# One Trainium2 kernel for attention and routed experts: new order on GpSimd, stores by GpSimd, two additions in PSUM, six row buffers, a moved group tail and filler matmuls

## The diff under test

GpSimd's step in the attention stage runs normalise, gather, features and one addition, where it ran normalise, features, combine, gather; `stack` has two buffers. Two additions to the projected output are made by TensorE, with identity matmuls into the same bank of PSUM. The head slots of some side tasks move, and the transfer of the second half of the shift rows comes a step later, at its start. In the block stage the stores are issued by GpSimd, SyncE only loads, and there are six row and weight buffers and three result buffers. In the group stage the loads of x are issued a step earlier, the transposes of the second norm and the two parts of the row (`high_part`, `low_part`) come a step later, the scales take one power where they took two, `take_q` goes from VectorE to ScalarE, and TensorE does 21 matmuls a step whose result nobody reads (`keep_warm`). Parts of the diff that rename or repeat are left out.

```diff
-PE_AT = dict(half1=0, out=3, merge=5, half0=8, project=11, v=2, shift0=6, x=9, qk=11, shift1=14)
-DVE_AT = dict(half1=1, statistics=0, out=4, shift0=5, half0=9, shift1=12)
-ACT_AT = dict(copy_out=2, v=3, merged=6, shift0=7, x=10, features=12, output=13, shift1=15)
+PE_AT = dict(half1=0, out=3, merge=6, half0=8, project=11, v=2, shift0=7, x=10, qk=12, shift1=15)
+DVE_AT = dict(half1=0, out=2, shift0=4, half0=7, shift1=12, statistics=1)
+ACT_AT = dict(shift1=0, copy_out=2, v=3, merged=7, shift0=8, x=10, output=12, features=13)
...
-XBUFS = 3
+XBUFS, YBUFS = 6, 3
...
-        y_sb = [sb(f"y{k}", [P, SUBS, E]) for k in range(2)]
+        y_sb = [sb(f"y{k}", [P, SUBS, E]) for k in range(YBUFS)]
...
+        ysel = [xa[p][:].rearrange("p (k s) e -> p k s e", k=TOPK) for p in range(2)]
...
-            def features_stack(n):
+            def features_stack(n, p):
 
                 pool.wait_ge(s_feat, n + 1)
-                if positive(n):
-                    pool.wait_ge(s_half_ps[1], n)
+                if positive(n - 1):
+                    pool.wait_ge(s_half_ps[1], n - 1)
...
                                    ALU.mult).then_inc(s_pool, 1)
                 pool.wait_ge(s_pool, own.next())
-                pool.tensor_copy(parts[:, :, 0:FEAT], feat[:].rearrange(flat)).then_inc(s_pool, 1)
+                pool.tensor_copy(parts[p][:, :, 0:FEAT], feat[:].rearrange(flat)).then_inc(s_pool, 1)
                 pool.wait_ge(s_pool, own.next())
                 for a in range(2):
-                    pool.tensor_copy(slots[:, a, :, 1 + a, :], slots[:, a, :, 0, :])
+                    pool.tensor_copy(slots[p][:, a, :, 1 + a, :], slots[p][:, a, :, 0, :])
                 for a in range(2):
-                    ins = pool.tensor_tensor(slots[:, a, :, 2 - a, :], feat[:, a], slots[:, a, :, 0, :],
+                    ins = pool.tensor_tensor(slots[p][:, a, :, 2 - a, :], feat[:, a], slots[p][:, a, :, 0, :],
                                              ALU.subtract)
                 ins.then_inc(s_stack, 1)
...
                 if positive(n):
                     pool.wait_ge(s_gxb, n)
-                pool.tensor_tensor(gt[:], var, epsilon[:], ALU.add).then_inc(s_pool, 1)
-                pool.wait_ge(s_pool, own.next())
-                pool.tensor_tensor(gr1[:], gt[:], minus_half[:], ALU.pow)
+                pool.tensor_tensor(gt[:, 0], var, epsilon[:], ALU.add)
+                pool.tensor_scalar(gt[:, 1], var, 1.0 + EPS, EPS * EPS, ALU.mult, ALU.add)
                 pool.tensor_scalar(gneg[:], gmv[:, :, 0], -1.0, None, ALU.mult).then_inc(s_pool, 1)
                 pool.wait_ge(s_pool, own.next())
-                pool.tensor_tensor(gt[:], gr1[:], gr1[:], ALU.mult)
-                pool.tensor_tensor(gb1[:], gneg[:], gr1[:], ALU.mult).then_inc(s_pool, 1)
-                pool.wait_ge(s_pool, own.next())
-                pool.tensor_tensor(gt[:], gt[:], var, ALU.mult).then_inc(s_pool, 1)
-                pool.wait_ge(s_pool, own.next())
-                pool.tensor_tensor(gt[:], gt[:], epsilon[:], ALU.add).then_inc(s_pool, 1)
-                pool.wait_ge(s_pool, own.next())
-                pool.tensor_tensor(gr2[:], gt[:], minus_half[:], ALU.pow).then_inc(s_pool, 1)
-                pool.wait_ge(s_pool, own.next())
-                pool.tensor_tensor(gr12[:], gr1[:], gr2[:], ALU.mult)
-                pool.tensor_tensor(gb12[:], gb1[:], gr2[:], ALU.mult).then_inc(s_gr, 1)
+                pool.tensor_tensor(gr[:].rearrange("p a t -> p (a t)"), gt[:].rearrange("p a t -> p (a t)"),
+                                   minus_half[:], ALU.pow).then_inc(s_pool, 1)
+                pool.wait_ge(s_pool, own.next())
+                pool.tensor_tensor(gb[:, 0], gneg[:], gr[:, 0], ALU.mult)
+                pool.tensor_tensor(gb[:, 1], gneg[:], gr[:, 1], ALU.mult).then_inc(s_gr, 1)
 
...
             def group_step(g, p):
-                late, tail, head, norm = group_present(g)
+                late, tail, head, norm, ahead = group_present(g)
                 own.count = 0
                 pool.sem_clear(s_pool)
                 if norm:
                     scales(g + 2)
                 if late:
+                    low_part(g - 1, 1 - p)
                     scatter(g - 1, 1 - p, 0, 3)
                 if tail:
                     scales2(g)
...
                     scatter(g - 1, 1 - p, 3, COLS)
                 if tail:
                     add_x(g, p)
-                    low_part(g, p)
                 if isinstance(g, int) and g == -2:
                     masks()
                     attention_scales()
...
             def gather(n, p):
 
                 if isinstance(n, int) and n == 0:
-                    for k in range(2):
-                        pool.wait_ge(s_yd[k], 16 * BLOCKS // 2)
-                pool.wait_ge(s_based[p], n * 16 + (32 - 16 * p))
+                    for k in range(YBUFS):
+                        pool.wait_ge(s_yd[k], 16 * ((BLOCKS - k + YBUFS - 1) // YBUFS))
+                pool.wait_ge(s_placein[p], n * 8 + (16 - 8 * p))
                 if positive(n - 1):
-                    pool.wait_ge(s_comb, n - 1)
-                pool.tensor_tensor(spare[:], epsilon[0:1, 0:1], epsilon[0:1, 0:1], ALU.add)
+                    pool.wait_ge(s_pr_ps, n - 1)
+                pool.tensor_tensor(spare[:], epsilon[0:1, 0:1], epsilon[0:1, 0:1], ALU.add).then_inc(s_pool, 1)
+                pool.wait_ge(s_pool, own.next())
                 for k in range(TOPK):
                     for st in range(ST):
                         pool.indirect_dma_start(ysel[p][:, k, st, :].bitcast(U32), None, expert_out,
                                                 bass.IndirectOffsetOnAxis(place[p][:, st, k:k + 1], 0)
                                                 ).then_inc(s_sel[p], 16)
 
-            def combine(n, p):
-
-                pool.wait_ge(s_z, n + 1)
+            def add_selected(n, p):
                 pool.wait_ge(s_sel[p], n * 32 + (64 - 32 * p))
-                pool.tensor_tensor(base_t[p][:], base_t[p][:], ysel[p][:, 0], ALU.add).then_inc(s_pool, 1)
-                pool.wait_ge(s_pool, own.next())
-                pool.tensor_tensor(base_t[p][:], base_t[p][:], ysel[p][:, 1], ALU.add).then_inc(s_pool, 1)
-                pool.wait_ge(s_pool, own.next())
-                pool.tensor_tensor(z_out[p][:], z_out[p][:], base_t[p][:], ALU.add).then_inc(s_comb, 1)
+                pool.tensor_tensor(ysel[p][:, 0], ysel[p][:, 0], ysel[p][:, 1], ALU.add).then_inc(s_ysum, 1)
+
+            def store_blocks():
+
+                pool.wait_ge(s_table, 1)
+                for i in range(BLOCKS):
+                    at = pool.value_load(table[0:1, 0, i:i + 1], min_val=0, max_val=XROWS - BLK)
+                    pool.wait_ge(s_y, i + 1)
+                    pool.dma_start(expert_out[bass.ds(at, BLK), :].rearrange("(s p) e -> p s e", p=P),
+                                   y_sb[i % YBUFS][:].bitcast(U32)).then_inc(s_yd[i % YBUFS], 16)
 
             def step(b, p):
                 prev, cur, nxt, prep, norm = present(b)
...
                 pool.sem_clear(s_pool)
                 if norm:
                     normalise_x(b + 3, 1 - p)
-                    features_stack(b + 3)
-                if not (isinstance(b, int) and not 0 <= b - 2 < NB):
-                    combine(b - 2, p)
                 if cur:
                     gather(b, p)
+                if norm:
+                    features_stack(b + 3, 1 - p)
+                if cur:
+                    add_selected(b, p)
...
+            store_blocks()
             rest_steps(pool, step)
...
-            def project_out(b):
+            def project_out(b, p):
+
                 if isinstance(b, int) and b == 0:
                     pe.wait_ge(s_dma_wo, 16 * H)
                 pe.wait_ge(s_oa, b + 1)
+                pe.wait_ge(s_ysum, b + 1)
+                pe.wait_ge(s_based[p], b * 8 + (16 - 8 * p))
                 for st in range(ST):
-                    ins = mm(misc[0][:, st * P:(st + 1) * P], oT_all[:, st * P:(st + 1) * P], wo[:])
+                    to = misc[0][:, st * P:(st + 1) * P]
+                    mm(to, oT_all[:, st * P:(st + 1) * P], wo[:], stop=False)
+                    mm(to, ident[:], base_t[p][:, st], start=False, stop=False)
+                    ins = mm(to, ident[:], ysel[p][:, 0, st], start=False)
                 ins.then_inc(s_pr_ps, 1)
 
...
-                late, tail, head, norm = group_present(g)
+                late, tail, head, norm, ahead = group_present(g)
                 if head:
                     hn_transposes(g + 1)
+                if tail:
+                    keep_warm(3)
+                if head:
                     causal_q(g + 1)
                 if late:
-                    router_logits(g - 1)
+                    h2_transposes(g - 1)
                 if head:
                     causal_k(g + 1)
+                if late:
+                    router_logits(g - 1)
                 if tail:
```

(149 more changed lines are left out.)

26 lines of the change are left out of this document (8 added, 18 removed).

## The computation

```python
def _L0_attn_ref(x, Wq, Wk, Wv, Wo):          # over the 256 positions of one batch element, 16 heads of 8
    q, k, v = split_heads(x @ Wq), split_heads(x @ Wk), split_heads(x @ Wv)
    qc = q - q.mean(axis=-1, keepdims=True)
    kc = k - k.mean(axis=-1, keepdims=True)
    cov = jnp.einsum('bhsd,bhtd->bhst', qc, kc) / D
    var_comp = jnp.var(q, axis=-1, ddof=1)[..., :, None] * jnp.var(k, axis=-1, ddof=1)[..., None, :] / D
    attn = jax.nn.softmax(cov + var_comp, axis=-1)
    out = jnp.einsum('bhst,bhtd->bhsd', attn, v)
    return out.transpose(0, 2, 1, 3).reshape(b, s, e) @ Wo

def _L0_ffn_ref(x, ...):                      # causal attention over the 32 elements of axis 0, per position
    hn = layernorm(x, ln1_w, ln1_b)
    q, k, v = jnp.split(hn @ in_proj_w.T + in_proj_b, 3, axis=-1)   # 16 heads of 8
    probs = jax.nn.softmax(jnp.where(causal, q k^T / sqrt(8), -inf), axis=-1)
    x1 = x + (probs v) @ out_proj_w.T + out_proj_b
    hn2 = layernorm(x1, ln2_w, ln2_b)
    topw, topi = jax.lax.top_k(softmax(hn2 @ router_w.T), 2)        # 2 of 8 experts
    y = sum over the two experts of topw * (gelu(hn2 @ w1[e]) @ w2[e])   # width 256
    return x1 + y

xn = _layernorm(x)
return x + _L0_attn_ref(xn, ...) + _L0_ffn_ref(xn, ...)
```

## The kernel as it stood

| | |
|---|---|
| time, median of 3 | 1929.62 us |
| the profiled execution's own time | 1940.55 us |
| its span | 1938.8 us |
| busy: TensorE matmul, weight load | 1116.8 us (58%), 672.5 us (35%) |
| busy: VectorE, ScalarE, GpSimd | 806.5, 652.1, 738.4 us (42%, 34%, 38%) |
| mean granted TensorE clock | 0.709 of full speed |
| groups, blocks, batch elements: about | 60 to 470, 515 to 965, 975 to 1939 us |
| GpSimd busy from 520 to 920 us | 0.0 us |
| TensorE idle before L947, by a transfer of wrow | 207.8 us |

### Profiler output for the unedited kernel

How to read it: one execution, slowest core, us unless ns; L and a number is a source line. 1 busy time by engine, 2 the same in 40 slices (tenths; PEclk the granted TensorE clock), 3 DMA queues, 4 the chain that set the end, 5 groups by cost and what they waited for, 6 DMA issues and landing times.

```text
span 1938.8 us, 34233 instructions
## 1 busy us (share of the span) xinstructions
PE 1116.8 (58%) x11686; PEld 672.5 (35%) x11686; DVE 806.5 (42%) x2190; ACT 652.1 (34%) x1299; POOL 738.4 (38%) x1167
## 2 busy tenths in 40 slices
PE   2665666665355545554667556565656566565667
PEld 1444544443134334443433223232322222232332
DVE  3666666664311111111165444453535353444442
ACT  1455555552111111111144333342434343333434
POOL 2266566564400000000054454544444444545454
PEclk9867677776577776777777667676767676776766
DMA  6212222221622222222200010101010000001001
GB/s 124 67 39 52 52 52 53 54 50 25 103 66 66 66 74 73 66 67 79 66 19 21 20 26 15 28 14 28 14 28 17 25 22 19 24 17 28 15 26 37
DMA packets 153539, 84.20 MB, mean 43 GB/s; under 512 B 39936, under 2 KB 143232, under 8 KB 153472
## 3 DMA queue, kind: packets, MB, share of 16 engines
q1 hardware_dynamic: 145280, 66.47, 13.6%
q0 software_dynamic: 8192, 16.86, 3.3%
HBM read 49.02 MB, written 33.73 MB: 43 GB/s over the span
## 4 chain that ended last, share of the span: by engine, by line
PE 27%; POOL 27%; issue 19%; SPq 9%; DMA 8%; DVE 5%; ACT 5%; another core or an unknown queue 1%; POOLq 0%; ACTq 0%; DVEq 0%
PE bank L686 22%; DMA wrow<-weight_rows 6%; POOL ysel L613 5%; POOL token_rows L568 3%; POOL xn L493 2%; POOL stack L523 2%; PE bank L947 2%; POOL sq L505 2%; DMA xg<-in_L_attn_x 1%; DVE y L1420 1%; SPq L1800 1%; ACT prob L1527 1%; POOL rstd L490 1%; POOL sq L507 1%; POOL stack L518 1%
## 5 line engine op out<-in xcount | busy, mean ns | idle before, releaser
L1135 DVE TENSOR_REDUCE rowmin<-bank 128x2 f32<-128x512 f32 x512 | 340.1, 688 | 497.6 <-PE bank L686 490.1
L1527 ACT ACTIVATE prob<-bank 128x512 f32<-128x512 f32 x512 | 300.9, 604 | 584.4 <-PE bank L686 581.4
L505 POOL TENSOR_TENSOR sq<-feat 128x512 f32<-128x512 f32 x32 | 33.3, 1042 | 748.3 <-PE bank L724 744.3
L686 PE MATMUL bank<-QKT 32*128 32x256 f16 x2048 | 225.8, 320 | 102.5 <-DMA QKT<-shiftT 85.3
L1655 ACT ACTIVATE hmid<-bank,wrow,up_scale 128x512 f32<-128x512 f32 x80 | 58.2, 774 | 380.9 <-PE bank L686 380.9
L686 PE MATMUL bank<-prob,V 128*25 128x256 f32 x2048 | 185.4, 494 | 1.2 <-ACT prob L1527 1.2
L947 PE MATMUL bank<-identh,xrow 128*128 128x128 f16 x320 | 41.4, 310 | 207.8 <-DMA wrow<-weight_rows 207.8
L686 PEld LDWEIGHTS bank<-QKT 32*128 32x128 f16 x2048 | 72.8, 100 | 253.5 <-issue 176.2
L696 PE MATMUL bank<-ident,xn 128*128 128x128 f32 x64 | 21.8, 445 | 228.5 <-POOL xn L493 228.4
L1412 DVE COPY turned<-bank 128x1024 f16<-128x1024 f16 x40 | 27.7, 692 | 284.0 <-PE bank L947 284.0
L568 POOL DMA_INDIRECT token_rows<-rows,spots x128 | 126.7, 990 | 37.6 <-issue 37.6
(11 more groups left out here) (223 smaller groups left out, 2067.1 us busy)
## 6 DMA issues: line engine op xcount, KB each, us to landing
xrow<-token_rows SPq DMA_DIRECT2D x40, 258.0 KB, 2.8
wrow<-weight_rows SPq DMA_DIRECT2D x40, 257.0 KB, 3.0
expert_out<-y SPq DMA_DIRECT2D x40, 256.0 KB, 2.2
token_rows<-xrow SPq DMA_DIRECT2D x16, 258.0 KB, 6.6
xg<-in_L_attn_x SPq DMA_DIRECT2D x64, 64.0 KB, 1.9
x_in<-in_L_attn_x SPq DMA_DIRECT2D x32, 128.0 KB
xa<-in_L_attn_x SPq DMA_DIRECT2D x64, 64.0 KB, 1.9
out_base<-acc SPq DMA_DIRECT2D x64, 64.0 KB, 1.7
```

Of the source, the lines that this page charges most:

```text
L505: pool.tensor_tensor(sq[:].rearrange(flat), eight, eight, ALU.mult).then_inc(s_pool, 1)
L686: return pe.matmul(o, l, r, start=start, stop=stop, skip_group_check=True)
L1135: dve.tensor_reduce(rowmin[h // 8][:, :, h % TILE_ROWS, h // TILE_ROWS % HALF], row_scores[i % 3][:].rearrange("p (s t) -> p s t", s=ST), ...
L1527: act.activation(prob[:, h % 8].rearrange("p t s -> p (t s)"), col_scores[h % 2][:], ACT.Exp, scale=exp_register).then_inc(s_exp, 1)
```

## Expected

Three stages in a row, in each of which TensorE stands still for a chain that the change cuts: 1930 - 200 (blocks) - 210 (attention) - 40 (groups) = 1480, stated as 1500 us for second waits, range 1410 to 1610.

## On the chip

The edit saved 32.2% of the run time.

The changed kernel takes 1312.91 us (median of 4 runs, 1305.62 to 1326.5) against 1934.15 us for the kernel before in the same comparison. The ratio is 0.6776, with a 95% interval of 0.6721 to 0.6832. One of the four runs, that of 1326.5 us, fell in a slower state, and the ratio is that of the other three. The profiled execution has a span of 1304.0 us.

What follows compares the result with a forecast made beforehand.

Steps and rivals of the forecast that it cites:

- the blocks: Expert blocks, about 450 us for 40: loads run ahead, TensorE's 5 to 6 us idle a block ends; about 200 us gone.
- attention: Attention stage, about 960 us: waits for normalised input and shift rows shrink, 31 to 24 us an element; 210 us gone.
- second waits: Whole kernel: further waits usually show, so the sum of 1480 us was raised to a forecast of 1500 us.
- that 6.2: Block stage: TensorE's own work a block, 1.0 + 3.0 to 3.7 + 1.5 to 2.2 us, left once loads run ahead.
- over 12 us was feared: Block stage, strongest way to slower: GpSimd's store takes over 12 us instead of 4; about 1960 us, slower given 0.02.
- next wait: Attention step: a wait, probably for exponentials or row maxima, keeps the rest of the gain beyond 7 us a step.
- the reserve: Attention step: the gain left uncounted for the next wait, so that 24 us each was expected, 7 us less.
- Groups: Causal groups, about 410 us, 16 steps of 25 us: 2.5 us a step less, 40 us gone.
- The three waits: Group step: statistics for the late load 2.6 us, GpSimd for statistics 6, TensorE for normalised rows up to 6.7; all go.

## Looking back

### Why the prediction was wrong

The direction was right, and the time was not: 1500 us was forecast, at the least 1410, and 1312.91 us was measured. The main cause of the measured outcome is that two closed chains were opened. In the block stage the load of a block no longer waits for the y (the scaled result) of three blocks earlier, because there are six buffers (286 of the 635 us between the two profiled executions). In the attention stage GpSimd's gather no longer stands between the features and the normalisation of the input, and no longer waits for a late load of the places, the row numbers that it gathers by (about 304 of the 327 us that this stage lost). Both stages were named, and both gains were sized too small: 200 us were forecast for the blocks and 210 us for attention. A further 20 us for second waits was kept back on the sum.

**Blocks: TensorE's own work was sized too long.** The prediction took this work from a timeline of the kernel before, about 6.2 us a block, and so forecast 200 us. Measured was 3.52 us a block and 286.3 us. Two things were in that 6.2. The rows of a timeline overlap, and the busy time in the kernel before was 215.7 us in 420 us, 5.6 us a block. And those matmuls ran at a mean granted clock of 0.73, with idle stretches of about 5 us between the blocks; without the idle stretches the granted clock is 1.00, which is 2.4 GHz, and the same matmul of the second product takes 278 ns instead of 399. Of the 7.4 us a block, 5.3 us are idle time and 2.1 us the shorter work. The Trainium skill, "TensorE: Matmul & The Clock Gate", Part 1, says that "the default state is throttled, and activity releases the throttle"; by that rule, this stage's traces agree: 0.73 with the waits, 1.00 without.

**Blocks: the cause was put in the wrong place.** The prediction said that the loading queue is late because it also waits for the result that it stores, and that six buffers and the move to GpSimd cure this together. With the stores moved, three result buffers and three row buffers a block takes 9.89 us; with six row buffers and the stores left in the loading queue it takes 3.55 us, against 3.52 us with both. The depth alone gives the gain. The price of a store by GpSimd was estimated at four times that of an indirect transfer, about 4 us, and over 12 us was feared; a 512-row store is recorded with 0.75 us of GpSimd's time, and it lands 3.0 us later.

**Attention: the step was given 24 us and took 20.0.** A step took 31.4 us before. The prediction found 7.5 us of waiting for the normalised input and 3.1 us for the shift rows, added 1 us for the additions on TensorE, and then kept back nearly 3 us for a next wait that no row showed. TensorE's idle time fell by 10.6 us a step, as much as the two waits together. The next wait is the row maxima, one of the two that it had named, at 1.5 us a step, and waits of 1.4 us for the normalised output went as well. TensorE's work was forecast to grow by 1 us and fell by 0.8, from 18.7 to 17.8 us a step, although 1.9 us of additions had come in: the mean granted clock rose from 0.70 to 0.86. So the reserve, and the work taken at the old clock, are what was mis-sized: 11.4 us less a step, where 7 were forecast.

**Attention: the way to the gain was told in part wrongly.** The prediction said that GpSimd normalised last and now normalises first. The normalisation opens the list in both kernels and still follows the features at the turn of the step; what moved is the gather, from ahead of the normalisation to behind it, where GpSimd otherwise waits for its next input. From the first features instruction to the end of the normalised input GpSimd took 21.4 us before and takes 9.8 us now. The prediction also left out that the gather waited 4.66 us of those 21.4 for the places. Loading them a step earlier, alone in the kernel before, took the attention stage from 972.6 to 869.5 us. The changed kernel with features ahead of the gather again and with the late release of the stack takes 846.5 us there, so the additions in PSUM, the moved slots and the transfer of the shift rows make 23.0 us together on top of the early places. The new order with the second stack buffer makes the last 200.7 us, to 645.8. What the slots, the transfer and the additions are worth under the new order was not measured, and neither is any of them alone. Put back alone in the changed kernel, features ahead of the gather costs 118.5 us, most of it as longer matmuls (TensorE busy 20.7 us a step instead of 17.8, at a mean granted clock of 0.72 instead of 0.86). The late release alone costs 5.8 us, no more than two profiles of the same stage differ by, so the second buffer that the prediction counted on shows no gain beside the new order.

**Groups: 40 us forecast, 21.7 us measured.** The three waits that the prediction named did go, but a step is still about 25 us. Waits of VectorE on the router's product (4.8 us a step) and of GpSimd on the row numbers (4.2 us) have come or grown, and the one of ScalarE on the merged transposes stayed (5.4 us, 5.1 before). The prediction gave the fillers 5 to 9 us of TensorE's time a step, mostly where it idled. They took 4.8 us a step, and without them this stage ended at 470.6 us, in the middle of the 464.3 to 477.9 us of the four profiles with them: no cost shows. Why this stage's step stays at 25 us was not followed further, and the cause stays open.

### What to carry to other kernels

TensorE's work that is read from rows between waits is read at the clock granted there (0.73 in the block stage here, 1.00 without the waits): when a change takes the waits away, look for the shortest duration of the same instruction in the trace (for the second product of a block here 272 ns beside a median of 421 in the kernel before; without the waits its mean was 278) and give that as the floor, beside the mean. A pipeline that comes round through a buffer's release was cured here by depth (3.55 us a block instead of 10.93), and who issues the store mattered little (3.52 us). Where one engine works through a list, write down each chain that comes back to the list and what it costs per turn. Here it was 31.0 us in the kernel before, 27.0 us with features ahead of the gather and the late release, and 24.0 us with that order alone. Work that nothing waits for, as the gather here, belongs where the engine would wait anyway, and a second buffer helps only with the order that needs it.

### What was not expected of the hardware

A store of 512 rows that GpSimd issues is recorded with 0.75 us of its time, less than one indirect transfer of 128 rows (0.98 us). It lands after 3.0 us, both in the changed kernel (DMA engines busy 73% in the block stage) and with three row buffers (26%). The one that SyncE issues lands after 2.2 us in the kernel before (23%), and after 2.6 us with six row buffers (72%).

A busy TensorE was not always granted the higher clock. In the changed kernel one attention step takes 17.7 us at a granted clock of 1.00, which is 2.4 GHz, and the next one, with the same work, 23.3 us at a mean of 0.71, with TensorE busy 21.3 us of it. With features put back ahead of the gather TensorE was busy 364.5 of 420 us at a mean of 0.72, and every step took about 23.9 us; in the changed kernel it was busy 374.9 of 420 us at 0.86. In the first the matmuls on QKT took 321 ns, in the second 296 ns. In the group stage 21 fillers a step raised the busy time from 159.6 to 204.5 of 250 us and the clock from 0.74 to 0.75 only, and to 0.79 in one of four profiles. What sets the grant there was not settled.
